# Second edge pass in order of rising tile count with its two-layer network inside, and two row normalisations shared with ScalarE

## The diff under test

Pass 2 takes its blocks by rising tile count, with the order, tile, slot and edge-product rows that were made for pass 3. Its ring of gathered tiles has 16 slots in place of 32. `dense` goes: one block per 16 steps is staged by ScalarE, transposed and multiplied by TensorE, copied by VectorE inside the loop, and the last 5 blocks follow it. In the row normalisations ahead of pass 2 and of pass 3, chunks 1, 3 and 5 are squared (with the accumulator) and scaled by ScalarE block by block; ahead of pass 3 the root is taken per chunk as exp(-0.5 ln) with one Newton step, and the later exponential and product follow chunk by chunk. Edge tiles by size, turned and stored as indices, are made ahead of pass 2 (before, the store was ahead of pass 2 too, but waited for only ahead of pass 3). The diff, cut to its core:

```diff
 HALF = RING // 2
 SQ = 5
 TURN_AT = 5
+ON_ACT = ((), (1, 3, 5), (1, 3, 5))
 OWN_ADD = 13
-SLOTS = (32, 32, 16, 64)
+SLOTS = (32, 16, 16, 64)
 COLS = 32
 BEHIND = (1, 1, 1, 12)
...
@@ -344,8 +345,10 @@
         def squares(n, c):
-            if n > 0:
+            if n == 1:
                 return A[:, cut(c), :]
+            if n == 2:
+                return first_rows(c)
             at = M0 + 4 * P + c % 2 * 16 * D
...
+
+            if c in ON_ACT[n]:
+                eng.wait_ge(act_rows, 1 + sum(len(o) for o in ON_ACT[:n]) + ON_ACT[n].index(c) + 1)
+            else:
+                eng.wait_ge(ln_scl, own_count(n, c))
         def cut(c):
...
             sp.dma_start(idx_dram, idx).then_inc(s_idx, 16)
             sp.wait_ge(s_idx, 16)
+            def table_rows(L, c):
+                if L == 1:
+                    wait_scaled(sp, 1, c)
+                else:
+                    sp.wait_ge(tab2_ready, c + 1)
+                sp.dma_start(tab[L].rearrange("(b p) f -> p b f", p=P)[:, c * DU:(c + 1) * DU, :],
+                             (H, A2)[L - 1][:, c * DU:(c + 1) * DU, :]).then_inc(tab_wr[L], 16)
+
             for L in range(4):
-                if L == 2:
-                    sp.wait_ge(added, 2 * (STEPS + 1))
-                    sp.wait_ge(s_rstored, 16 * 7)
-                    for i, t in enumerate((block_of_step, slot32_of_step, t1_of_step, done_of_tile)):
+                if L == 1:
...
@@ -764,6 +773,18 @@
                     w = (w3, w4x)[which]
                     pe.matmul(PS[:, 5 + 2 * which, 0:(D, D + 3)[which]], job[2 + which], w[:, :], start=True, stop=True).then_inc(jp, 1)
+                def layer_turn(g):
+                    pe.wait_ge(d_st, layer_job(g, NB))
+                    pe.transpose(PS[0:D, 4, 0:P], layer_place[0][0][:, 0:D], ident[:, :]).then_inc(d_tr, 1)
+
+                def layer_first(g):
+                    pe.wait_ge(d_tc, layer_job(g, NB))
+                    pe.matmul(PS[0:D, 5, 0:P], w1[:, :], layer_place[0][1][0:D, :], start=True, stop=True).then_inc(d_m1, 1)
+
...
@@ -776,7 +797,16 @@
                     pipelined(pe, (0, edge_products), (0, sum_tile), pauses=PAUSES(static_rows, order_blocks, order_tiles, order_steps),
                               jobs=((4, turn_own), (10, project_own)))
...
             def square(n, c):
-                act.wait_ge(ln_cen, c + (n * CH + 1))
-                if n == 0 and c >= 2:
-                    act.wait_ge(ln_ssq, c - 1)
+                if c in ON_ACT[n]:
+                    act.wait_ge(ln_mean, c + (n * CH + 1))
+                    if n == 2 and c >= 2:
+                        act.wait_ge(ln_ssq, own_count(2, c - 2))
+                    act.nop(nofuse=True)
+                    for i, b in enumerate(range(c * DU, (c + 1) * DU)):
+                        last = act.activation(squares(n, c)[:, i, :], X[:, b, :], ACT.Square, bias=st1[:, b:b + 1], accum_out=st2[:, b:b + 1])
...
+
+            def guess(c):
+                act.wait_ge(ln_var, c + (2 * CH + 1))
+                link(act.activation(ends[:, 1, cut(c)], st2[:, cut(c)], ACT.Ln, bias=col[:, 5:6], scale=1.0 / D))
+                act.activation(ends[:, 1, cut(c)], ends[:, 1, cut(c)], ACT.Exp, scale=-0.5).then_inc(ln_dev, 1)
+
+            def scale_rows_of(n, c):
+                if c not in ON_ACT[n]:
+                    return
+                act.wait_ge(ln_inv, c + (n * CH + 1))
+                act.nop(nofuse=True)
+                for b in range(c * DU, (c + 1) * DU):
+                    last = act.activation(H[:, b, :], X[:, b, :], ACT.Relu, bias=st1[:, b:b + 1], scale=st2[:, b:b + 1])
+                last.then_inc(act_rows, 1)
             def copy_first(j):
...
             def load_edge_products(g, k):
                 if k % HALF == 0:
-                    act.load(tregs[k:k + HALF], t1_of_step[:, bass.DynSlice(g * RING + k, HALF)])
+                    act.load(tregs[k:k + HALF], product_of_step[:, bass.DynSlice(g * RING + k, HALF)])
                 t = act.snap(tregs[k], min_val=1, max_val=z.TILES)
                 act.dma_start(eer[:, k, :], ee_dram[bass.DynSlice(t, 1), :, :].rearrange("a e f -> (a e) f")).then_inc(ee_in[k], 16)
+            act.wait_ge(src_c, 2 * len(SETS))
+            act.dma_start(idx2_dram, idx2).then_inc(s_idx, 16)
             for q in range(4):
                 act.wait_ge(ee_out[q], 16 * ITERS + 16)
+            act.wait_ge(ea_mm, 4 * ITERS)
+            act.wait_ge(s_rloaded, 16 * 5)
             for k in range(RING):
                 load_edge_products(0, k)
-            act.wait_ge(src_c, 2 * len(SETS))
...
+                act.copy(layer_place[0][0][:, 0:D], A[:, bass.DynSlice(b, 1), :].rearrange("p a f -> p (a f)")).then_inc(d_st, 1)
+
+            def relu_layer(g):
+                act.wait_ge(d_m1, layer_job(g, NB))
+                act.activation(layer_place[0][2][0:D, :], PS[0:D, 5, 0:P], ACT.Relu, bias=b1c[:, 0:1],
+                               accum_out=st1[0:D, bass.DynSlice(g + (-WAIT), 1)]).then_inc(d_re, 1)
+
+            with_jobs(act, [(0, follow_steps(1)), (0, relu_message), (-RING, load_edge_products)], None, [(4, 0, stage_layer), (12, 0, relu_layer)])
             act.wait_ge(added, 2 * (STEPS + 1))
-            dense(1)
-            act.wait_ge(d_m2, NB)
-            act.activation(raw[0:D, 0, 0:z.LAST], rT[0:D, (DU - 1) % 4, 0:z.LAST], ACT.Copy, accum_out=st1[0:D, NB - 1:NB]).then_inc(bn_act, 1)
+            act.wait_ge(d_m2, LAYER_TAIL)
+            for i in TAIL:
+                b = act.value_load(block_of_job[:, bass.DynSlice(ITERS + i, 1)], min_val=0, max_val=NB - 1)
+                act.copy(layer_place[i][0][:, 0:D], A[:, bass.DynSlice(b, 1), :].rearrange("p a f -> p (a f)")).then_inc(d_st, 1)
+            act.wait_ge(s_bnp, 1)
+            for i in TAIL:
+                at = LAYER_TAIL + i
+                act.wait_ge(d_m1, NB + at + 1)
+                act.activation(layer_place[i][2][0:D, :], PS[0:D, (5 + i) % 8, 0:P], ACT.Relu, bias=b1c[:, 0:1],
+                               accum_out=st1[0:D, at:at + 1]).then_inc(d_re, 1)
+            act.wait_ge(d_re, NB)
...
-            lagged(CH, (0, normalised), (3, lambda c: square(2, c)))
-            act.wait_ge(ln_var, 3 * CH)
-            act.activation(st2[:, :], st2[:, :], ACT.Sqrt).then_inc(ln_dev, CH)
+            def exp_rows(c):
+                wait_scaled(act, 2, c)
...
+            lagged(CH, (0, lambda c: square(2, c)), (1, guess), (3, lambda c: scale_rows_of(2, c)), (4, exp_rows))
             sregs = [act.alloc_register(f"act_slot{k}") for k in range(RING)]
@@ -1141,8 +1203,6 @@
                               rows[:, 0:D + 2]).then_inc(tab_wr[3], 16)
             act.sem_inc(tab_wr[3], 16)
-            act.preload_act_table_set("natural_log_exp_and_others")
-            act.wait_ge(s_rloaded, 16 * 4)
             with_jobs(act, [(0, follow_steps(2))], None, [
                 (10, 0, lambda g: turned_copy(0, g)), (14, 0, deviation_root), (2, 1, lambda g: turned_copy(1, g)), (4, 1, place_rows)])
...
-                dve.reduce_sum(st2[:, cut(c)], squares(n, c), axis=AX).then_inc(ln_ssq, 1)
-                dve.wait_ge(ln_ssq, at)
+                dve.wait_ge(ln_sq, c + (n * CH + 1))
+                if c not in ON_ACT[n]:
+                    dve.reduce_sum(st2[:, cut(c)], squares(n, c), axis=AX).then_inc(ln_ssq, 1)
+                    dve.wait_ge(ln_ssq, own_count(n, c))
+                if n == 2:
+                    dve.tensor_scalar(ends[:, 0, cut(c)], st2[:, cut(c)], -0.5 / D, -0.5 * LN_EPS, ALU.mult, ALU.add).then_inc(ln_var, 1)
+                    return
                 dve.tensor_scalar(st2[:, cut(c)], st2[:, cut(c)], 1.0 / D, LN_EPS, ALU.mult, ALU.add).then_inc(ln_var, 1)
...
                 dve.wait_ge(ln_dev, c + (n * CH + 1))
                 dve.nop(nofuse=True)
-                dve.reciprocal(st2[:, cut(c)], st2[:, cut(c)]).then_inc(ln_inv, 1)
+                root, shift = st2[:, cut(c)], st1[:, cut(c)]
+                if n == 2:
+                    first = ends[:, 1, cut(c)]
+                    link(dve.tensor_tensor(root, first, first, ALU.mult))
+                    link(dve.tensor_tensor(root, root, ends[:, 0, cut(c)], ALU.mult))
+                    last = dve.scalar_tensor_tensor(out=root, in0=root, scalar=1.5, in1=first, op0=ALU.add, op1=ALU.mult)
+                else:
+                    last = dve.reciprocal(root, root)
+                if c in ON_ACT[n]:
+                    link(last)
+                    last = dve.tensor_tensor(shift, shift, root, ALU.mult)
+                last.then_inc(ln_inv, 1)
             def scale(n, c):
+                if c in ON_ACT[n]:
+                    return
                 dve.wait_ge(ln_inv, c + (n * CH + 1))
                 dve.scalar_tensor_tensor(out=H[:, cut(c), :], in0=H[:, cut(c), :], scalar=0.0, in1=chunk_of(st2[:, cut(c)]), op0=ALU.max, op1=ALU.mult).then_inc(ln_scl, 1)
-            def norm(n, extra={}):
```

(111 more changed lines are left out.)

90 lines of the change are left out of this document (48 added, 42 removed).

## The computation

```python
def _L1_gnn_ref(x, edge_index, edge_attr, We, be, W1, b1, W2, b2, gamma, beta):
    msg = jax.nn.relu(x[src] + edge_attr @ We + be)
    aggr = jax.ops.segment_sum(msg, dst, num_segments=x.shape[0])
    h = x + aggr
    h = jax.nn.relu(h @ W1 + b1) @ W2 + b2
    mean = jnp.mean(h, axis=0)
    var = jnp.mean(jnp.square(h - mean), axis=0)
    h = (h - mean) * jax.lax.rsqrt(var + BN_EPS) * gamma + beta
    return jax.nn.relu(h)
...
h = jnp.maximum(_layernorm(x, axis=-1), 0.0)
x = x + _L0_gnn_ref(h, edge_weight, ...)      # pass 1: weighted sum of gathered rows
h = jnp.maximum(_layernorm(x, axis=-1), 0.0)
x = x + _L1_gnn_ref(h, ...)                   # pass 2: above
h = jnp.maximum(_layernorm(x, axis=-1), 0.0)
x = x + _L2_gnn_ref(h, ...)                   # pass 3: softmax over a node's edges, per feature
h = jnp.maximum(_layernorm(x, axis=-1), 0.0)
x = x + _L3_gnn_ref(h, ...)                   # pass 4: attention, one score per edge
```

## Where the time went without the edit

| | before |
|---|---|
| time, median of 3 runs | 8349.7 us (8348.3 to 8351.34) |
| the profiled execution, its own time | 8351.46 us |
| its span in the trace | 8349.6 us |
| GpSimd busy | 6004.2 us (72%), 6306 instructions |
| TensorE busy | 5550.0 us (66%) |
| VectorE busy | 5173.1 us (62%) |
| ScalarE busy | 1743.3 us (21%) |
| granted TensorE clock, mean | 0.553 |
| DMA, mean | 82 GB/s, 680.64 MB |
| chain that ended last | GpSimd 54%, issue 26%, TensorE 6%, DMA 5%, VectorE 4% |

### Profiler output for the unedited kernel

How to read it: one execution, slowest core, us unless ns; L and a number is a source line. 1 busy time by engine, 2 the same in 40 slices (tenths; PEclk the granted TensorE clock), 3 DMA queues, 4 the chain that set the end, 5 groups by cost and what they waited for, 6 DMA issues and landing times.

```text
span 8349.6 us, 181053 instructions
## 1 busy us (share of the span) xinstructions
PE 5550.0 (66%) x18689; PEld 4049.5 (48%) x18690; DVE 5173.1 (62%) x20421; ACT 1743.3 (21%) x7061; POOL 6004.2 (72%) x6306
## 2 busy tenths in 40 slices
PE   6677777777465655655736666666665777777775
PEld 4455455445344444444524544445444555555554
DVE  5555555655666666666665555555556777777677
ACT  2000000000222222222320111111112333333334
POOL 5777777777577777777437777777776777777774
PEclk7555555655555555555656666666665555555555
DMA  4544444344333333333223333333332333333332
GB/s 107 104 95 98 93 97 96 94 94 97 96 82 81 82 81 81 82 81 82 53 74 80 82 82 82 82 81 82 82 82 62 69 70 68 70 68 70 69 69 64
DMA packets 977758, 680.64 MB, mean 82 GB/s; under 512 B 749197, under 2 KB 849757, under 8 KB 977692
## 3 DMA queue, kind: packets, MB, share of 16 engines
q0 software_dynamic: 226320, 388.68, 21.1%
q10 hardware_dynamic: 579188, 256.12, 12.1%
q1 hardware_dynamic: 172184, 35.17, 2.1%
HBM read 564.19 MB, written 115.11 MB: 81 GB/s over the span
## 4 chain that ended last, share of the span: by engine, by line
POOL 54%; issue 26%; PE 6%; DMA 5%; DVE 4%; DVEq 2%; POOLq 1%; ACT 1%; SPq 1%; ACTq 0%
POOL gathered_rows L632 41%; POOL R L632 13%; PE PS L756 3%; DMA R<-table,staged_index 2%; DMA gathered_rows<-table,staged_index 2%; DVEq L1379 1%; DVEq L1387 1%; PE PS L744 1%; PE PS L730 0%; POOLq L630 0%; SPq L537 0%; DVE work L1399 0%; DVE R L1468 0%; PE PS L684 0%; PE PS L726 0%
## 5 line engine op out<-in xcount | busy, mean ns | idle before, releaser
L632 POOL DMA_INDIRECT gathered_rows<-table,staged_index x4689 | 4461.7, 952 | 1700.2 <-issue 1383.2
L756 PE MATMUL PS<-gathered_rows,work 128*128 x6656 | 2097.5, 463 | 1147.1 <-DVE work L1399 531.8
L756 PEld LDWEIGHTS PS<-gathered_rows,work 128*128 128x128 f32 x6656 | 1580.2, 296 | 1922.4 <-issue 1887.2
L632 POOL DMA_INDIRECT R<-table,staged_index x1563 | 1486.4, 951 | 510.9 <-issue 454.7
L756 PE MATMUL PS<-work 128*128 128x96 f32 x3328 | 1170.8, 475 | 799.7 <-ACT work L1066 780.9
L830 PE MATMUL PS<-gathered_rows,work 128*128 128x98 f32 x3328 | 1171.2, 471 | 477.2 <-ACT gathered_rows L1216 391.5
L756 PEld LDWEIGHTS PS<-work 128*128 128x128 f32 x3328 | 833.8, 311 | 1136.9 <-ACT work L1066 1089.9
L1422 DVE TENSOR_TENSOR R<-R,PS 128x96 f32 (+1 forms) x3328 | 1012.1, 304 | 461.2 <-PE PS L756 356.3
L1399 DVE TENSOR_SCALAR work<-iota,dst_in_block 128x128 f32<-128x128 f32 x3328 | 991.2, 298 | 402.5 <-issue 392.7
L830 PEld LDWEIGHTS PS<-gathered_rows,work 128*128 128x128 f32 x3328 | 856.3, 318 | 648.9 <-ACT gathered_rows L1216 411.9
L1414 DVE TENSOR_TENSOR work<-gathered_rows,R 128x96 f32<-128x96 f32 x1664 | 434.3, 261 | 668.5 <-ACTq L993 647.7
(11 more groups left out here) (363 smaller groups left out, 3820.6 us busy)
## 6 DMA issues: line engine op xcount, KB each, us to landing
edge_products<-R ACTq DMA_DIRECT2D x416, 192.0 KB
R<-edge_products ACTq DMA_DIRECT2D x1664, 48.0 KB
gathered_rows<-table,staged_index POOLq DMA_INDIRECT x4689
R<-dst_rows_of_step ACTq DMA_DIRECT2D x208, 256.0 KB
R<-in_eaT ACTq DMA_DIRECT2D x416, 64.0 KB
R<-table,staged_index POOLq DMA_INDIRECT x1563
staged_index<-src_of_tile SPq DMA_DIRECT2D x588, 4.0 KB
table<-R SPq DMA_DIRECT2D x7, 1344.0 KB, 10.0
```

The lines of the kernel that those rows point to most:

```text
L632: pool.indirect_dma_start(ering[L][:, k % SLOTS[L], 0:W], None, tab[L], bass.IndirectOffsetOnAxis(ap=ib[:, k % COLS:k % COLS + 1], axis=0) ...
L756: pe.matmul(PS[:, k % 4, 0:W], sel[:, k % 4, :], rhs, start=True, stop=True).then_inc(summed[L], 1)
```

## Measured

Slower: a run takes 3.2% more time than it did.

The changed kernel is slower. It takes 8619.2 us, median of 4 runs (8617.2 to 8621.13), against 8349.64 us (8348.3 to 8351.34) before: a ratio of 1.0321, with a 95% interval of 1.0309 to 1.0334, some 270 us more. The prediction was 8254 us.

What follows compares the result with a forecast made beforehand. The prediction took GpSimd's gathers to bound pass 2, with the gain between the passes. Its terms 80 + 8 + 4 + 4 = 96 us off gave 8254 us, 8 times in 10 between 8228 and 8288.

Steps and rivals of the forecast that it cites:

- GpSimd sets the pace inside pass 2, at 1.25 us per tile: In pass 2, GpSimd's gathers cost 1.25 us per tile whatever the block order, if the other engines keep up.
- The per-block job adds under 3 us to each engine per 16 steps: In pass 2, the job adds under 3 us per 16 steps to each other engine; nothing counted for the pass.
- The strongest way to the other side: Pass 2 falls behind GpSimd by 0.07 us per step or more, costing 116 us: 8370 us; slower by over 0.2%: 0.04.
- All of the 88 us of the network behind the loop goes but a tail of 8: Between pass 2 and pass 3, `dense` for 98 blocks goes except 5 blocks' tail: 80 us off the path.
- 8 us off the normalisation: Ahead of pass 3, VectorE gives three chunks' work to ScalarE, which pays 11 us per chunk: 8 us off.
- 4 more for the table: Ahead of pass 3, the table's chunks are ready earlier: 4 us more off.
- 4 ahead of pass 2: Ahead of pass 2, sharing gives perhaps 8 us; waiting for the indices by size takes half back: 4 us.

## Review

### Why the prediction was wrong

The change costs 270 us because VectorE, not GpSimd, sets the pace of the second pass after it. VectorE's queue has to load the numbers of the block, of the step and of the slot into registers, 8 steps at a time, and what stands behind a load in the queue waits for it. In natural order two such loads of 0.60 us per 8 steps fitted into the time in which VectorE waited for gathered tiles, 2.4 us per 16 steps. In the order by size there are four, the step numbers twice, at 0.81 us mostly: 6.3 us per 16 steps. 16 steps rose from 18.86 to 22.35 us, and the pass from 1958.4 to 2300.7 us. With the second load of the step numbers gone, and nothing else changed, the kernel took 8443.0 us; with no load of step numbers at all, and everything else of the change in place, 8268.6 us, 81 us below the 8349.6 us of before, with the pass at 1959.8 us. (In that kernel the one-hot takes the column of another step, at the same size; it measures the cost and is no replacement.) The other way round, the kernel before with two more such loads per 8 steps took 8460.8 us in one run, 115 us more. With as few loads as before the change, the time is within 15 us of the 8254 that were forecast: of the terms that were wrong, this is by far the largest.

- **GpSimd sets the pace inside pass 2, at 1.25 us per tile.** Right for the kernel before. In the after kernel GpSimd issued 809 gathers in 1,200 us instead of 959 and waited 223.6 us for free slots.
- **The per-block job adds under 3 us to each engine per 16 steps, and nothing is counted for the pass itself.** This is the step that failed: the pass cost 342.3 us more, and the term was put at nothing. The estimate went by the busy time that the job adds to each engine, and VectorE's, 829 of 1,200 us before or 69%, seemed to leave room; no term stood for its queue. The loads of registers are not in the busy time. VectorE, now the limit, reads as 61% busy (727 of 1,200 us, the job's copies with it), less than before and less than GpSimd's 64%. The page of the Trainium skill "Perfetto Trace Analysis", section "Identifying the Most-Contended Engine", finds the bottleneck among VectorE, ScalarE and GpSimd by the highest occupancy. In this stretch the trace differs: that rule points to GpSimd, and the measurement decides. Its section "Sequencer Loop" has the sequencer push engine instructions into a queue and start control instructions in its own microcode. That a register load is of that second kind is my reading; it fits the trace, where VectorE is idle for 2.58 us while three loads of 0.81 us run.
- **The diff had the cause in it.** It replaces a function with two register loads by one with three, and makes the one-hot, the first of two stages of lag 0, depend on one of them, so that this load is kept twice. The loads themselves were in the trace of before, and the prediction put no price on them. The lines of the diff:

```diff
+            def load_by_size_and_slots(g, k):
+                load_by_size(g, k)
+                dve.load(slots[k:k + HALF], slot32_of_step[:, bass.DynSlice(g * RING + k, HALF)])
...
-                    s = dve.snap(nats[k], min_val=0, max_val=STEPS - 1) if L == 2 else g * RING + k
+                    s = dve.snap(nats[k], min_val=0, max_val=STEPS - 1) if L > 0 else g * RING + k
```

- **The strongest way to the other side: 16 slots, blocks out of order and queues coupled by the job put pass 2 behind GpSimd, by 0.07 us per step.** The direction and the place were right, the mechanism was not: with two loads per 8 steps the order, the 16 slots and the job together cost the pass 1.4 us. Rounds without a job ran at 22.1 us per 16 steps, those with it at 22.4. The size was 0.21 us per step.
- **All of the 88 us of the network behind the loop goes but a tail of 8.** The mechanism held: the tail of 5 blocks takes 9.1 us (4462.2 to 4471.3). But the last block sum of the loop ended 22.8 us behind the last gather, where it had been 9.8, as VectorE had fallen behind. GpSimd's stand between the passes so shrank by 68.4 us and not by the forecast 92; with VectorE no longer behind it shrank by 81.
- **8 us off the normalisation, 4 more for the table, 4 ahead of pass 2.** From the first residual to the first gather of pass 3 it was 86.1 us and is 83.1: 3 us, not 12. This size was missed too. ScalarE had been priced about right (10.1 us per chunk against 11), but that made it the longer engine, and VectorE waited for it. Given back to VectorE alone, both normalisations cost 11 us more. Ahead of pass 2 the sharing gives 7.3 us, and the stand is still only 1.0 us shorter than before, so something else in that stretch takes some 6 us back; that it is the store and reload of the indices by size wasn't tried.

What stays open: why a load of 8 registers takes 0.60 us in one loop and 0.81 in another; why only a third of the time that loads of 16 registers saved reached the pace; and some 1 us per 16 steps by which VectorE is slower outside its loads of 8 than in natural order with four loads per 8 steps (16.0 against 14.9 us). The queue's register arithmetic accounts for at most 0.4 us of that (5.44 against 5.08 us) and the job for 0.3, and the two may overlap.

### What to carry to other kernels

Before moving work onto an engine with idle time, look at what its queue does in the gaps: register loads, register arithmetic and waits are no busy time, and an engine at 60% can be full. Count the loads that a computed index brings, per step, and compare the whole period of the queue, not the busy share, with the pace of the engine that sets it. A loop helper that is reused with another set of stages can repeat them; the counts of the instruction view (216 against 108) show it in one query.

### What the runs showed of the hardware

- How long a load of registers from on-chip memory takes goes by its registers, but not by them alone. On VectorE one register took 0.53 us in the second pass and 0.33 us in the third, 8 took 0.59 to 0.84 us in the second pass, and 16 took 1.31 us; on SyncE one register took 262 ns at the least. The Trainium skill, page "DMA: Bandwidth & Descriptors", section "Latency and other measured facts", gives a `tensor_load` a floor of about 600 ns. The loads of 8 come close (592 ns at the least); the single ones lie below it.
- The same load of 8 registers took 0.60 us in the second pass in natural order (also with four loads per 8 steps) and mostly 0.81 us where the blocks go by tile count, in the second pass after the change and in the third already before it. Without the load of the step numbers, that of the slots went back to 0.60 us, while that of the blocks took 0.60 and 0.82 us in turn. The cause is open.
- A square with accumulator on ScalarE, 128 x 96, is two instructions of 361 and 188 ns, of which 14 pairs took 5.0 us; a rectified scaling of the same size with a scale and a bias per row is listed at 452 ns, and 14 took 5.1 us.
